# Layers stage: transposes moved from TensorE to DMAs, banks and stage order rearranged

**Profile.** How to read it: one execution, slowest core, us unless ns; L and a number is a source line. 1 busy time by engine, 2 the same in 40 slices (tenths; PEclk the granted TensorE clock), 3 DMA queues, 4 the chain that set the end, 5 groups by cost and what they waited for, 6 DMA issues and landing times. The chain is left out here.

```text
span 3902.5 us, 62397 instructions
## 1 busy us (share of the span) xinstructions
PE 3590.5 (92%) x15695; PEld 2278.2 (58%) x15695; DVE 3268.1 (84%) x4490; ACT 2105.5 (54%) x4287; POOL 2351.6 (60%) x2882
## 2 busy tenths in 40 slices
PE   6878999999999999569999999999999999999698
PEld 5655565565565555335555555555555555566586
DVE  7745777777777677689999999999999999999597
ACT  3215676666666666544445554554555445445564
POOL 6713323323323323178888888888888888776563
PEclk9989999999999999889999999999999999999899
DMA  5511334334334334420011110111111111200884
GB/s 160 155 46 45 83 66 82 83 66 82 83 66 81 83 66 80 90 102 24 24 46 32 34 41 19 46 32 43 32 32 38 26 43 32 42 0 0 270 286 157
DMA packets 647541, 275.10 MB, mean 70 GB/s; under 512 B 544929, under 2 KB 585506, under 8 KB 647458
## 3 DMA queue, kind: packets, MB, share of 16 engines
q1 hardware_dynamic: 620162, 251.37, 24.9%
q10 hardware_dynamic: 23200, 18.61, 1.8%
q0 software_dynamic: 4096, 4.20, 0.6%
HBM read 137.80 MB, written 136.31 MB: 70 GB/s over the span
## 5 line engine op out<-in xcount | busy, mean ns | idle before, releaser
L1476 ACT ACTIVATE scan_S<-scan_S,scan_alpha 128x256 f32<-128x256 f32 x2048 | 788.4, 448 | 847.2 <-DVE scan_Sq L1559 533.8
L1349 POOL TENSOR_TENSOR scan_uk<-scan_u,scan_qk 128x512 f32<-128x512 f32 x1024 | 1105.6, 1101 | 79.1 <-POOL scan_u L1339 69.7
L1706 PE MATMUL scan_S<-scan_uk,scan_ident 128*128 128x512 f32 x2048 | 1026.0, 616 | 53.2 <-ACT scan_S L1476 32.2
L1718 PE MATMUL scan_p_o<-scan_Sq,scan_ident 128*128 128x256 f32 x4096 | 967.0, 379 | 0.0
L1718 PEld LDWEIGHTS scan_p_o<-scan_Sq,scan_ident 128*128 128x128 f32 x4096 | 778.5, 190 | 322.8 <-issue 243.1
L1549 DVE TENSOR_TENSOR scan_Sk<-scan_S,scan_qk 128x1024 f32<-128x1024 f32 x512 | 626.2, 1223 | 31.1 <-PE scan_S L1706 30.1
L1553 DVE TENSOR_REDUCE scan_r<-scan_Sk 128x64 f32<-128x1024 f32 x512 | 626.9, 1224 | 17.6
L1559 DVE TENSOR_TENSOR scan_Sq<-scan_S,scan_qk 128x1024 f32<-128x1024 f32 x512 | 621.1, 1213 | 2.0 <-PE scan_S L1706 1.9
L1706 PEld LDWEIGHTS scan_S<-scan_uk,scan_ident 128*128 128x128 f32 x2048 | 343.6, 189 | 473.2 <-POOL scan_uk L1349 364.2
L1029 PE MATMUL lay_p_y<-lay_w,lay_hid 128*128 128x256 f32 x2048 | 457.2, 381 | 33.1 <-ACT lay_hid L944 31.3
L1029 PEld LDWEIGHTS lay_p_y<-lay_w,lay_hid 128*128 128x128 f32 x2048 | 384.1, 190 | 98.4 <-issue 48.7
(11 more groups left out here) (221 smaller groups left out, 4456.1 us busy)
## 6 DMA issues: line engine op xcount, KB each, us to landing
scratch_qkv<-lay_conv_out SPq DMA_DIRECT2D x378, 128.0 KB, 3.4
scan_qk<-scratch_qkv SPq DMA_DIRECT2D x128, 256.0 KB, 2.7
scratch_residual<-emb_x SPq DMA_DIRECT2D x64, 256.0 KB, 2.1
lay_res<-scratch_residual ACTq DMA_DIRECT2D x32, 512.0 KB, 4.2
scratch_hidden<-lay_h SPq DMA_DIRECT2D x32, 512.0 KB, 3.7
scratch_gate<-lay_gate SPq DMA_DIRECT2D x32, 512.0 KB, 4.7
scan_v<-scratch_qkv SPq DMA_DIRECT2D x64, 256.0 KB, 3.6
fin_o<-scratch_o SPq DMA_DIRECT2D x64, 256.0 KB, 3.8
```

Of the source, the lines that this page charges most:

```text
L1349: nc.gpsimd.tensor_tensor(uk[x][:, gs], us, over_d(1, slot, at, t), ALU.mult).then_inc(uk_ready[x], 1)
L1476: last = nc.scalar.activation(S[x][:, g], S[x][:, g], ACT.Copy, scale=alpha[:, x * GC + g, bass.ds(n, 1)])
L1706: last = nc.tensor.matmul(S[x][:, bank * 2:bank * 2 + 2].rearrange("p g e d -> p (g e d)"), ident[:], uk[x][:, bank * 2:bank * 2 + 2].rear ...
L1718: last = nc.tensor.matmul(p_o[slot][:, 0:2 * G * DH], ident[:], Sq[:, slot, e].rearrange("p t g d -> p (t g d)"), start=(e == 0), stop=(e ...
```

**Starting point.**

| What | Value |
| --- | --- |
| Median of 3 runs | 3907.32 us (3906.98 to 3908.36) |
| Profiled execution | 3904.24 us, its span 3902.5 us |
| TensorE busy, whole span | 92% |
| VectorE, ScalarE, GpSimd busy | 84%, 54%, 60% |
| L1029, down projection, from 400 to 1600 us | 1856 products, 64 a turn: 29 turns in 1200 us, 41.4 us each |
| TensorE's longest waits there | 29.2 us on the gelu (L944), 18.6 us on the copied modes (L780), 14.7 us on the low half (L795) |
| L716 and L720, GpSimd's two row additions | 2.36 us each |
| One rows' sum with its statistics (L837, L750, L755) | 923.78 to 927.04 us |
| GpSimd's addition to h (L725) | 933.96 to 936.31 us |
| Third statistics, as far as L755 | 937.22 to 939.16 us |
| Residual load, issued by ScalarE (L888) | 937.12 us |

**Computes.**

```python
x = irfft(modes) + residual                       # inverse transform
x = layernorm(x, ln1_g, ln1_b)
h = gelu(x @ mlp_w1 + mlp_b1)                     # 256 -> 1024
x = layernorm(x + h @ mlp_w2 + mlp_b2, ln2_g, ln2_b)
hidden = x
xn = layernorm(x)
q, k, v = (silu(short_conv(xn @ W + b, taps)) for each of q, k, v)
alpha, beta, gate = sigmoid(xn @ Wa + ba), sigmoid(xn @ Wb + bb), silu(xn @ Wg + bg)
```

**Change tried.** The two transposes by TensorE and the copies behind them are replaced by two transposing DMAs on SyncE's queue, issued ahead of its stores. The freed PSUM banks (`p_z`) take projections that shared `p_y`. Six projections instead of two come before TensorE's wait for the rows' sum. The turning of the modes moves behind that wait and to another bank. VectorE does the rows' sum (`after_mlp`) before the next item's low half and scaling (`front_scale`), and splits the convolutions three and three instead of four and two. The down projection waits for each gelu rather than for the last. Nothing changes on GpSimd.

```diff
...
         x2_halves = s.sb("x2_halves", [P, SLOTS, 2, NT, D], FP16)
-        x2t = s.sb("x2t", [P, H2, 2, W], FP16)
+        x2t = s.sb("x2t", [P, 2, NT, H2, P], FP16)
         hid = s.sb("hid", [P, HK, W])
...
         xn_halves = s.sb("xn_halves", [P, SLOTS, 2, NT, D], FP16)
-        xnt = s.sb("xnt", [P, H2, 2, W], FP16)
+        xnt = s.sb("xnt", [P, 2, NT, H2, P], FP16)
         pre = s.sb("pre", [P, NQ, 2, KC - 1 + T])
...
         b_norm = b_conv + 3 * H2 * KC
-        p_t = [s.ps(f"p_t{i}", [P, 2, 512], FP16) for i in range(2)]
+        p_z = [s.ps(f"p_z{i}", [P, 512]) for i in range(2)]
         p_inv = [s.ps(f"p_inv{i}", [P, 512]) for i in range(2)]
...
-        p_proj = p_inv + p_y + p_inv + p_y + p_y[0:1]
+        p_proj = p_inv + p_z + p_inv + p_z + p_y[0:1]
+        p_modes = p_y[1]
...
         x3_scaled, x3_ready, x3b_ready = s.sem("x3_scaled"), s.sem("x3_ready"), s.sem("x3b_ready")
-        x2_turned, x2t_ready = s.sem("x2_turned"), s.sem("x2t_ready")
+        x2_turned, xn_turned = s.sem("x2_turned"), s.sem("xn_turned")
         up_done, gelu_done, down_done, x4_ready = s.sem("up_done"), s.sem("gelu_done"), s.sem("down_done"), s.sem("x4_ready")
...
         h_stored = s.sems("h_stored")
-        xn_turned, xnt_ready = s.sem("xn_turned"), s.sem("xnt_ready")
         proj_done, pre_ready, conv_step, conv_done, silu_done = (s.sem("proj_done"), s.sem("pre_ready"),
...
         conv_stored, gate_stored, ab_stored = s.sems("conv_stored", NQ), s.sem("gate_stored"), s.sem("ab_stored")
-        v_gate, p_gate = s.sem("v_gate"), s.sem("p_gate")
+        v_gate, p_gate, s_gate = s.sem("v_gate"), s.sem("p_gate"), s.sem("s_gate")
         rows_loaded, w2_loaded = s.sem("rows_loaded"), s.sem("w2_loaded")
...
                     sp.sem_inc(sm, 16)
+                for sm in (x2_turned, xn_turned):
+                    sp.sem_inc(sm, 16 * SLOTS)
                 sp.dma_start(ident[:], d["ident"]).then_inc(loaded, 16)
...
                 sp.dma_start(w2[:], d["w2"].rearrange("(c p) n -> p c n", p=P)).then_inc(w2_loaded, 16)
+
+                def turn_x2(i, slot):
+
+                    sp.wait_ge(x2_split, done(i))
+                    sp.wait_ge(up_done, done((i - 1) * HK + HK - 1))
+                    sp.sem_inc(s_gate, 1)
+                    sp.dma_start(x2t[:].rearrange("p k j h t -> p (k j h) t"), x2_halves[:, slot].rearrange("p k j n -> p (k j n)"),
+                                 transpose=True).then_inc(x2_turned, 16)
+
+                def turn_xn(i, slot):
+
+                    sp.wait_ge(xn_split, done(i))
+                    sp.wait_ge(proj_done, done((i - 1) * USES + USES - 1))
+                    sp.sem_inc(s_gate, 1)
+                    sp.dma_start(xnt[:].rearrange("p k j h t -> p (k j h) t"), xn_halves[:, slot].rearrange("p k j n -> p (k j n)"),
+                                 transpose=True).then_inc(xn_turned, 16)
...
-                turns(sp, [(store_qkv, 3), (store_gates, 2), (store_hidden, 1)], NP)
+                turns(sp, [(turn_xn, 2), (turn_x2, 0), (store_qkv, 3), (store_gates, 2), (store_hidden, 1)], NP)
                 for n in range(NQ):
...
             def _(dve):
-                for sm in (mix_t_ready, x2t_ready, x2_ready, x2_split, xn_split, x3_scaled, x4_ready, h_scaled, conv_done):
+                for sm in (mix_t_ready, x2_ready, x2_split, xn_split, x3_scaled, x4_ready, h_scaled, conv_done):
                     dve.sem_inc(sm, HEAD_START)
...
                     dve.wait_ge(inverted, done(i - 1))
-                    nc.vector.tensor_copy(mix_t[:], p_h[0][:, 0:D]).then_inc(mix_t_ready, 1)
-
-                def copy_x2(i, slot):
-
-                    dve.wait_ge(x2_turned, done(i))
-                    dve.wait_ge(up_done, done((i - 1) * HK + HK - 1))
-                    for hf in range(H2):
-                        last = nc.vector.tensor_copy(x2t[:, hf], p_t[hf][:])
-                    last.then_inc(x2t_ready, 1)
+                    nc.vector.tensor_copy(mix_t[:], p_modes[:, 0:D]).then_inc(mix_t_ready, 1)
...
                     dve.wait_ge(high, done(i))
-                    dve.wait_ge(turned, done(i - SLOTS))
+                    dve.wait_ge(turned, stored_to(i))
                     nc.vector.scalar_tensor_tensor(out=halves[:, slot, 1], in0=x, scalar=ROW_SCALE, in1=halves[:, slot, 0],
...
                 def convolve_first(i, slot):
-                    convolve(i, range(4))
+                    convolve(i, range(3))
...
                 def convolve_rest(i, slot):
-                    convolve(i, range(4, NQ))
+                    convolve(i, range(3, NQ))
...
                 turns(dve, [(copy_modes_turned, 0), (third_stats, 2), (front, 0), (convolve_first, 3), (split_xn, 2),
-                            (convolve_rest, 3), (front_scale, 0), (after_mlp, 1), (copy_x2, 0), (scale_h, 1)], NP)
+                            (convolve_rest, 3), (after_mlp, 1), (front_scale, 0), (scale_h, 1)], NP)
...
             def _(act):
-                for sm in (x2_high, xn_high, gelu_done, xnt_ready, pre_ready, silu_done, gate_ready, ab_ready, *normed):
+                for sm in (x2_high, xn_high, gelu_done, pre_ready, silu_done, gate_ready, ab_ready, *normed):
                     act.sem_inc(sm, HEAD_START)
...
                     act.wait_ge(normed[n], done(i))
-                    act.wait_ge(turned, done(i - SLOTS))
+                    act.wait_ge(turned, stored_to(i))
                     nc.scalar.activation(halves[:, slot, 0], x, ACT.Copy, scale=ROW_SCALE).then_inc(high, 1)
...
                                   d["residual"][bass.ds(i * 2, 2)].rearrange("b p c n -> p b c n")).then_inc(res_loaded[slot], 16)
-
-                def copy_xn(i, slot):
-
-                    act.wait_ge(xn_turned, done(i))
-                    act.wait_ge(proj_done, done((i - 1) * USES + USES - 1))
-                    for hf in range(H2):
-                        last = nc.scalar.activation(xnt[:, hf], p_t[hf][:], ACT.Copy)
-                    last.then_inc(xnt_ready, 1)
...
-                turns(act, [(load_residual, 0), (mlp, 1), (last_norm, 2), (first_norm, 0), (copy_xn, 2), (activate, 3),
+                turns(act, [(load_residual, 0), (mlp, 1), (last_norm, 2), (first_norm, 0), (activate, 3),
                             (project_first, 2), (second_norm, 1), (project_rest, 2), (take_gates, 2)], NP)
...
             def _(pe):
-                for sm in (mix_turned, inverted, x2_turned, up_done, down_done, xn_turned, proj_done):
+                for sm in (mix_turned, inverted, up_done, down_done, proj_done):
                     pe.sem_inc(sm, HEAD_START)
...
                     for hf in range(H2):
-                        last = nc.tensor.transpose(p_h[0][:, hf * P:(hf + 1) * P], mix[:, slot, hf], ident[:])
+                        last = nc.tensor.transpose(p_modes[:, hf * P:(hf + 1) * P], mix[:, slot, hf], ident[:])
                     last.then_inc(mix_turned, 1)
-
-                def turn_x2(i, slot):
-
-                    pe.wait_ge(x2_split, done(i))
-                    pe.wait_ge(xnt_ready, done(i - 2))
-                    for hf in range(H2):
-                        for part in range(2):
-                            for j in range(NT):
-                                last = nc.tensor.transpose(p_t[hf][:, part, j * P:(j + 1) * P],
-                                                           x2_halves[:, slot, part, j, hf * P:(hf + 1) * P], ident16[:])
-                    last.then_inc(x2_turned, 1)
...
                 def mlp_up(i, slot):
-                    pe.wait_ge(x2t_ready, done(i))
-
-                    pe.wait_ge(mix_t_ready, done(i))
+                    pe.wait_ge(x2_turned, stored_to(i + SLOTS))
                     for k in range(HK):
...
                             for m, (of_w, of_x) in enumerate(HALVES):
-                                last = nc.tensor.matmul(p_h[k % 2][:, :], w1[:, of_w, c, k * P:(k + 1) * P], x2t[:, c, of_x],
+                                last = nc.tensor.matmul(p_h[k % 2][:, :].rearrange("p (j t) -> p j t", t=P), w1[:, of_w, c, k * P:(k + 1) * P], x2t[:, of_x, :, c],
                                                         start=(c + m == 0), stop=(c == H2 - 1 and m == 2))
                         last.then_inc(up_done, 1)
-
-                def turn_xn(i, slot):
-
-                    pe.wait_ge(xn_split, done(i))
-                    for hf in range(H2):
-                        for part in range(2):
-                            for j in range(NT):
-                                last = nc.tensor.transpose(p_t[hf][:, part, j * P:(j + 1) * P],
-                                                           xn_halves[:, slot, part, j, hf * P:(hf + 1) * P], ident16[:])
-                    last.then_inc(xn_turned, 1)
...
                         for k in range(HK):
+                            if j == 0:
+                                pe.wait_ge(gelu_done, done(i * HK + k))
```

(24 more changed lines are left out.)

**Predicted.** The prediction took a loop through VectorE, GpSimd and ScalarE as the bound: 42.2 us, about 44.3 us a turn with the later residual load, against 41.4 before; 31 turns add about 90 us, giving 3,995 us, range 3,925 to 4,110.

**After the run.** The edit cost 1.9% of the run time.

The changed kernel takes 3982.51 us (3980.03 to 3984.41, 6 runs) against 3907.66 us: 1.0192 times the time before, 95% interval 1.0182 to 1.0203, so it is 75 us slower. The profiled execution took 3984.41 us, its span 3982.2 us.

The account below looks back on a forecast made before the run.

Parts of the forecast that it names:

- The loop and its size up to the third norm: Layers stage, from the rows' sum: scaling of h 14.6 us behind it instead of 8.9, third statistics' end at 20.3 us.
- The residual load: ScalarE issues it behind the gates, about 4 us later; it takes 4.8 us, so the residual sum starts near 22.8, not 20.3 us.
- TensorE off the loop: Layers stage: the loop needs 42.2 us a turn without any TensorE work; TensorE alone would need about 38 us.
- The old turn: Layers stage before the change: a turn takes 41.4 us, against which the forecast set its new turn of about 44.3 us.
- the summed loop: Rows' sum to third statistics 20.3 us, residual sum with statistics 3.3 us, convolutions with the other low half 18.6 us: 42.2 us.
- The transposing DMAs: No duration was known; they must land about 13 us after the low half, else the time exceeds the forecast.
- TensorE alone at about 38 us: Layers stage: without 32 transposing products (2.1 us) and waits of about 1.1 us, a turn by TensorE alone falls to about 38 us.
- the other outcome at 3,810 us: The norm's latency overlaps more than read and TensorE remains the limit, at about 3,810 us; chance of faster 0.12.

**Why the prediction was right, and where its sum was not.**

**The main cause.** In the changed kernel VectorE does the rows' sum of one item before the low half and the scaling of the next. GpSimd works in a fixed order: it first adds two rows to that scaled tensor (4.7 us together) and only then computes the second norm's scales. So the scales wait for work that VectorE now does later, the scaling of h comes 14.5 us behind the rows' sum instead of 8.9, and what follows in the loop, the modes for TensorE and the third norm, is late by as much. With VectorE's two stages exchanged back and everything else left as changed the kernel took 3812.6 us instead of 3982.5; with VectorE's new order kept, but GpSimd computing the scales first, it took 3808.5 us. Either end of the same dependence, removed alone, takes away about 170 us. The forecast named this dependence.

**The loop and its size up to the third norm: right.** The forecast had the scaling of h 14.6 us and the end of the third statistics 20.3 us behind the rows' sum; the trace has 14.46 and 20.1 us (939.80 less 919.72). A turn was put at 44.3 us and takes 44.4, but its last 2 us came about in another way.

**The residual load: wrong.** The forecast let it hold VectorE for about 2.5 us a turn, by letting ScalarE issue it only behind the gates. It was issued at 932.98 us, in the middle of the second norm on ScalarE and 4.5 us before the gates' last activation ended (937.47), and VectorE's residual sum at 939.82 us shows no wait for it. Nor does the forecast's sum close: 42.2 us and 2.5 us make 44.7, not the 44.3 that it gave.

**TensorE off the loop: wrong, and it hid the first error.** The forecast summed a path of 42.2 us through VectorE, GpSimd and ScalarE and held TensorE to be off it. There is a second path from the scaling of h: modes copied, inverse transform, up projection, gelu, and from there both the down projection and ScalarE's high half. TensorE waited 4.3 us on it, its granted clock then showed 0.50, and the inverse transform and the up projection took 2.6 us more than at 1.00 (2.09 + 12.16 against 1.14 + 10.53). VectorE then waited 2.15 us for the high half (58.1 / 27), about what the residual load had wrongly been charged. Putting the low half behind four convolutions again removed this wait and no time: 3983.2 us, the same 2.1 us going to a wait for the down projection. With 18 products in TensorE's wait, so that the clock stayed at 1.00, the time was 3915.1 us and a turn 42.2 us on average, the forecast's loop as it was summed.

**The old turn: taken too short.** The forecast set its loop against 41.4 us; the rows' sums give 41.8 us before. So 31 turns at 2.9 us made 90 us, where 31 turns at 2.5 us are 79 us in the stage, and 75 us in the whole kernel.

**How much of the size was luck.** Against the true old turn the summed loop of 42.2 us costs 0.4 us a turn, 12 us in all, which would have been about 3,920 us, below the forecast's range of 3,925 to 4,110. Measured, that loop without the clock's fall is the 3915.1 us with the 18 products, 67 us below the changed kernel. These 67 us go through the clock and TensorE, which the forecast did not have; they were covered by a charge of about the same size for a load that holds nothing. So the cause and the direction were forecast, and the nearness of the total to 3,995 us was luck.

**The transposing DMAs: rightly left out of the sum.** They land 4.3 us after their issue. The up projection's lands near 928.6 us and is needed at 938.0, the other near 960.0 and is needed at about 963.6; in both kernels near 3810 us the median is 4.3 us too.

**TensorE alone at about 38 us, and the other outcome at 3,810 us: near.** With GpSimd's scales first, a turn took 38.7 us, 1.5 us of it TensorE's one wait, and the kernel 3808.5 us. That outcome was reached only with an order changed; as it stood, the change had put the norm's latency back on the path.

What stays open: the 94 us that the remaining parts of the change gain, once VectorE's old order is back, were not divided among the transposing DMAs, the new banks and TensorE's order.

On the clock, the Trainium skill says in "TensorE: Matmul & The Clock Gate", section "What's actually happening", that the clock has two states, half or all of the pulses, 1.2 or 2.4 GHz, and that activity releases the throttle. The rows here agree: 0.50 to 0.52 behind the wait of 4.3 us, the lower level, and 1.00 before that wait and again from 941.50 us.

**What to carry to other kernels.**

Before exchanging two stages on one engine, follow what each releases through the fixed order of every other engine: here VectorE's stages looked independent, but GpSimd serves one strictly behind the other. Sum each closed loop through several engines and set it beside the busiest engine's own time; taking work off that engine brings nothing if another loop is as long. If TensorE comes to stand in a wait as long as the 4.3 us here, price its products behind that wait at the lower clock too. Take a turn's length from one stage's start to the same stage's start some turns later: a count of bursts in a window gave 41.4 us here instead of 41.8.

**What the runs showed of the hardware that was not expected.**

The wait of 4.3 us was followed by 5.5 us at a granted clock of about half, while the waits of 1.5 and 1.7 us in the two kernels near 3810 us left it at 1.00. Work that is thrown away made the changed kernel 67 us faster (3982.5 to 3915.1 us): with 18 products in the wait the granted clock behind it was 1.00 instead of 0.50.

ScalarE's queue issued a load while the activations before it in the program were still to run, 4.5 us ahead of the last one's end (932.98 against 937.47 us).

A transposing DMA of 512 KB within SBUF (128 x 2048 fp16 values) took 4.3 us from issue to landing, and its issue showed 1.5 us (median, for the projections) and 2.0 us (for the up projection) on SyncE. The Trainium skill, "DMA: Bandwidth & Descriptors", section "Latency and other measured facts", gives transposing DMAs an effective 261 GB/s where the middle dimension is not contiguous, and about 350 to 400 GB/s where it is; at 261 the transfer would be an estimated 2.0 us. The measured 4.3 us counts from the issue and so is not a transfer alone; it decides.
